# Router logits of an attention and mixture-of-experts kernel: the router's weights made stationary, in four column quarters

**Profiler page.** The page is one execution under the profiler, slowest core; times in us unless marked ns, Lnnn a source line. Parts: engine busy times, 40 slices in busy tenths (PEclk is TensorE's granted clock), DMA queues, the critical chain, the costliest instruction groups (busy, mean ns, idle before and its releaser), DMA issues.

```text
span 766.6 us, 18735 instructions
## 1 busy us (share of the span) xinstructions
PE 737.8 (96%) x4220; PEld 590.7 (77%) x4221; DVE 518.2 (68%) x1681; ACT 464.4 (61%) x1820; POOL 376.9 (49%) x373
## 2 busy tenths in 40 slices
PE   7988999999999999999999987999999999999997
PEld 5765777777777777776776677889999999999666
DVE  4854647475878858485869654566666666666798
ACT  2665777677786868676751414656666666666300
POOL 1002152325566666666467745766666666666300
PEclk9999999999999999999999999999999999999999
DMA  8811163323445454559937949987777777766997
GB/s 307 276 43 51 47 202 129 125 97 137 143 147 166 154 170 155 193 187 372 347 115 259 386 137 299 302 262 217 234 229 237 231 227 230 229 198 192 405 414 329
DMA packets 110063, 164.46 MB, mean 215 GB/s; under 512 B 11493, under 2 KB 94515, under 8 KB 108467
## 3 DMA queue, kind: packets, MB, share of 16 engines
q1 hardware_dynamic: 96127, 121.81, 49.0%
q0 software_dynamic: 13824, 41.96, 15.1%
q10 hardware_dynamic: 52, 0.01, 0.0%
HBM read 90.01 MB, written 78.97 MB: 220 GB/s over the span
## 4 chain that ended last, share of the span: by engine, by line
PE 75%; POOL 6%; issue 5%; DMA 4%; DVE 4%; ACT 3%; SPq 2%; ACTq 0%; DVEq 0%; POOLq 0%
PE psum L1844 17%; PE psum L1637 13%; PE psum L1725 12%; PE psum L1573 9%; PE psum L1851 8%; PE psum L1757 6%; POOL expert_lists L794 3%; PE psum L1772 2%; PE psum L1596 2%; ACT sm L954 2%; DMA xblk<-expert_lists 2%; PE psum L1683 2%; POOL sm L808 2%; PE psum L1611 1%; DMA expert_lists<-rows,slot 1%
## 5 line engine op out<-in xcount | busy, mean ns | idle before, releaser
L837 POOL DMA_INDIRECT y_d<-sm,yrow x160 | 154.0, 962 | 97.6 <-DVE yrow L1506 73.2
L1844 PE MATMUL psum<-xbT,w_now 128*128 128x128 f32 x1280 | 171.1, 277 | 0.5 <-DVE xbT L1499 0.3
L808 POOL TENSOR_TENSOR sm<-sm,sinv 128x1232 f32<-128x1232 f32 x32 | 71.9, 2248 | 184.3 <-DVE sinv L1168 184.3
L954 ACT ACTIVATE sm<-psum,nmax 128x77 f32<-128x77 f32 x512 | 157.9, 370 | 5.7 <-DVE nmax L1161 5.4
L1844 PEld LDWEIGHTS psum<-xbT,w_now 128*128 128x128 f32 x1280 | 156.6, 193 | 3.1 <-issue 1.9
L794 POOL DMA_INDIRECT expert_lists<-rows,slot x128 | 125.8, 983 | 59.8 <-issue 35.2
L1725 PE MATMUL psum<-big,pT 128*128 (+1 forms) x640 | 143.6, 379 | 0.0
L1637 PE MATMUL psum<-big,xnT 128*128 (+2 forms) x384 | 139.4, 513 | 0.0
L1725 PEld LDWEIGHTS psum<-big,pT 128*128 128x128 f32 x640 | 119.1, 190 | 14.9
L954 ACT ACTIVATION_READ_ACCUMULATOR sm<-psum,nmax 128x1 f32 x512 | 128.9, 252 | 0.0
L1637 PEld LDWEIGHTS psum<-big,xnT 128*128 128x128 f32 x384 | 70.8, 191 | 56.6 <-issue 51.1
(11 more groups left out here) (204 smaller groups left out, 980.3 us busy)
## 6 DMA issues: line engine op xcount, KB each, us to landing
xblk<-expert_lists SPq DMA_DIRECT2D x160, 160.0 KB
y_d<-zero SPq DMA_DIRECT2D x32, 512.0 KB, 4.0
big<-y_d SPq DMA_DIRECT2D x8, 2048.0 KB, 18.0
big<-in_L_ffn_W SPq DMA_DIRECT2D x16, 320.0 KB, 6.8
expert_lists<-expert_lists SPq DMA_DIRECT2D x32, 160.0 KB
xin<-in_x SPq DMA_DIRECT2D x36, 128.0 KB, 2.5
xres<-in_x SPq DMA_DIRECT2D x8, 512.0 KB, 5.6
x_d<-x SPq DMA_DIRECT2D x8, 512.0 KB, 3.1
```

The source lines that it names most:

```text
L808: pool.tensor_tensor(e3, e3, sinv[:, t % 2, :].unsqueeze(2).to_broadcast([P, NH, SK]), ALU.mult).then_inc(s["probs_ready"], 1)
L837: pool.indirect_dma_start(out=y_d, out_offset=bass.IndirectOffsetOnAxis(ap=yrow[:, q:q + 1], axis=0), in_=eo[:, q, :], in_offset=None).the ...
L954: last = nc.scalar.activation(sm[:, t % 2, h * SK:(h + 1) * SK], head_scores(h, h + 1), ACT.Exp, bias=nmax[:, t % 2, h:h + 1], accum_out=s ...
L1844: last = mm(bank(2 + q % 2)[:, i * P:(i + 1) * P], w_now[:, q % 2, i, k, :], xbT[:, q % 2, k, :], start=k == 0, stop=k == KC - 1)
```

**Starting point.**

| what | before |
|---|---|
| time, median of three runs | 770.14 us (769.39 to 770.85) |
| the profiled execution's own time | 768.39 us |
| its span | 766.6 us |
| PE busy | 737.8 us (96%) |
| DVE busy | 518.2 us (68%) |
| ACT busy | 464.4 us (61%) |
| POOL busy | 376.9 us (49%) |
| mean granted TensorE clock | 0.995 |
| share of PE in the chain that ended last | 75% |

**Computes.**

```python
x  = x + cross_attention(layernorm(x), ctx)        # 16 heads, 77 context rows, D = 256
xf = layernorm(x).reshape(T, 256)                  # T = 4096 tokens
scores = softmax(xf @ Wg)                          # Wg is 256 x 32: the router
weights, indices = top_k(scores, 4)                # four experts for each token
# each expert takes its tokens in order, up to a capacity; swiglu; weighted sum; plus the shared expert
```

**Patch.** For the seven groups inside the stage, the logits are made the other way round: `wg` is the stationary operand (32 columns) and the transposed tokens move through it (128 columns). Tile tt of the group writes its 32 logits to PSUM partitions 32 tt to 32 tt + 31, so that the four tiles lie in four column quarters of the array. ScalarE copies the result to `lT`, in the place of the copy to `logits`. One step later, behind the scores, TensorE transposes `lT` back into `m_ps`, from where VectorE reads directly. VectorE now takes the maxima of the scores ahead of the logits, and ScalarE takes the exponentials of the logits between the first six heads (HB = 6) and the other ten. The eighth group keeps the old path. Three semaphores are merged into others.

```diff
+            def make_lT():
+                for k in range(KC):
+                    for tt in range(TG):
+                        last = mm(m_ps[tt * E:(tt + 1) * E, 0:P], wg[:, k, :], xn2T[:, k, tt * P:(tt + 1) * P],
+                                  start=k == 0, stop=k == KC - 1)
+                return last
...  TensorE, step
+                if t == 1 and live(j2, p2):
+                    wait(pe, "lT_sbuf", num(j2, p2) + 1)
+                    transpose(m_ps[:, P:2 * P], lT[:, :]).then_inc(s["logits_psum"], 1)
                 if t == 2 and live(j2, p2):
                     wait(pe, "earlier_ready", num(j2, p2))
-                    wait(pe, "logits_sbuf", num(j2, p2) + 1)
+                    wait(pe, "lshifted", num(j2, p2) + 1)
                     wait(pe, "mask_ready", num(j2, p2) + 1)
...
                 if t == 0 and live(j2, p2):
                     wait(pe, "xn2T_sbuf", num(j2, p2) * 2 + 2)
-                    for tt in range(TG):
-                        last = make_logits(tt)
-                    last.then_inc(s["logits_psum"], 1)
+                    make_lT().then_inc(s["lT_psum"], 1)
...  ScalarE
+            def take_lT(jr, pr):
+                g = num(jr, pr)
+                wait(act, "logits_psum", g)
+                wait(act, "lT_psum", g + 1)
+                nc.scalar.activation(lT[:, :], m_ps[:, 0:P], ACT.Copy).then_inc(s["lT_sbuf"], 1)
...
-                if t == 1 and live(*g2):
+                routed = t == 1 and live(*g2)
+                if live(j, p):
+                    exp_scores(j, p, t, 0, HB if routed else NH)
+                if routed:
                     exp_logits(*g2)
-                if live(j, p):
-                    exp_scores(j, p, t)
+                if live(j, p) and routed:
+                    exp_scores(j, p, t, HB, NH)
...
                 if t == 0 and live(*g2):
-                    take_logits(*g2)
+                    take_lT(*g2)
...  VectorE
-            def shift_logits(jh, ph):
+            def shift_logits(jh, ph, of_last=False):
                 g = num(jh, ph)
-                wait(dve, "logits_sbuf", g + 1)
-                nc.vector.tensor_reduce(lmax[:, :], logits[:, :, :], AX, ALU.max).then_inc(s["lmax_ready"], 1)
+                if of_last:
+                    wait(dve, "logits_sbuf", 1)
+                else:
+                    wait(dve, "logits_psum", g + 1)
+                of = logits[:, :, :] if of_last else m_ps[:, P:2 * P].rearrange("p (t e) -> p t e", t=TG)
+                nc.vector.tensor_reduce(lmax[:, :], of, AX, ALU.max).then_inc(s["lmax_ready"], 1)
                 wait(dve, "lmax_ready", g + 1)
-                nc.vector.tensor_tensor(lexp[:, :, :], logits[:, :, :], over_e(lmax[:, :]), ALU.subtract
+                nc.vector.tensor_tensor(lexp[:, :, :], of, over_e(lmax[:, :]), ALU.subtract
                                         ).then_inc(s["lshifted"], 1)
...
-                if t == 1 and live(*g2):
-                    shift_logits(*g2)
                 if live(j, p):
                     maxima(j, p, t)
+                if t == 1 and live(*g2):
+                    shift_logits(*g2)
```

More of the change, by code:

```diff
@@ L211, in attention_moe_kernel @@
         logits = sb("logits", [P, TG, E], scope=p1)
+        lT = sb("lT", [P, P], scope=p1)
         lmax = sb("lmax", [P, TG], scope=p1)
@@ L278, in attention_moe_kernel @@
         s = {n: sem(n) for n in """consts_raw consts tables_raw
-            ld_ctx ld_bias ld_wq ld_wk ld_wk2 ld_wv ld_wo ld_bc ld_small weights ld_base zeroed filled dummy_filled
-            p0_psum p0_act p0_dve bo_h_ready bq_ready voT_padded wq_shift_ready wq_shifted
-            ln1_stats ln1_aggr ln1_step ln1_ready ln1g_ready pad_ready
+            ld_ctx ld_bias ld_wq ld_wk ld_wk2 ld_wv ld_wo ld_small weights ld_base zeroed filled dummy_filled
+            p0_psum p0_act p0_dve bo_h_ready bq_ready padded wq_shift_ready wq_shifted
+            ln1_stats ln1_aggr ln1_step ln1_ready ln1g_ready
             xn_ready xt_psum xnT_sbuf scores_psum nmax_ready exped inverted probs_ready
@@ L284, in attention_moe_kernel @@
             x2_stats mv3_ready ln3_step nmr3_ready rows_ready xn2T_psum xn2T_sbuf xn2T_stored
-            logits_psum logits_sbuf lmax_ready lshifted lexped lsum_ready linv_ready prob_ready top_ready topi_ready
+            lT_psum lT_sbuf logits_psum logits_sbuf lmax_ready lshifted lexped lsum_ready linv_ready prob_ready top_ready topi_ready
             topf_ready onehot_ready mask2_ready mask_ready gsum2_ready gsum_ready earlier_ready prefix_psum pos_sbuf base_ready
@@ L521, in _ @@
             for t_sb, v in ((gamma_b, gamma), (beta_b, beta)):
-                sp.dma_start(t_sb[:, :], v.partition_broadcast(P)).then_inc(s["ld_bc"], 16)
+                sp.dma_start(t_sb[:, :], v.partition_broadcast(P)).then_inc(s["ld_small"], 16)
             def load_experts(e0, e1, name):
@@ L786, in mark_tables @@
                 where(piece[:, 3:4], ALU.not_equal, -1.0, 1 - PIECES, 0, 1)
-                pool.wait_ge(s["ld_bc"], 32)
+                pool.wait_ge(s["ld_small"], 96)
             slots_due = counter(pool, "slot_ready", 3, 1)
@@ L929, in take_logits @@
                 g = num(jr, pr)
-                wait(act, "lshifted", g)
                 wait(act, "logits_psum", g + 1)
@@ L1126, in shift_wq @@
                                             ).then_inc(s["wq_shifted"], 1)
-            nc.vector.memset(voT[:, :, HK:HKP], 0.0).then_inc(s["voT_padded"], 1)
+            nc.vector.memset(voT[:, :, HK:HKP], 0.0).then_inc(s["padded"], 1)
             def norm1(half):
@@ L1201, in _ @@
                     dve.wait_ge(s["p0_psum"], number[q] + 1)
-                    nc.vector.memset(sm[:, :, HK:HKP], 0.0).then_inc(s["pad_ready"], 1)
+                    nc.vector.memset(sm[:, :, HK:HKP], 0.0).then_inc(s["padded"], 1)
             group_ln1(0, 1)
@@ L1370, in step @@
                     return
+                if live(j, p):
+                    maxima(j, p, t)
                 if t == 1 and live(*g2):
                     shift_logits(*g2)
-                if live(j, p):
-                    maxima(j, p, t)
                 if isinstance(j, int) and num(j, p) == 0:
@@ L1454, in _ @@
             add_shared(1)
-            shift_logits(*last_group)
+            shift_logits(*last_group, True)
             choose(*last_group)
@@ L1613, in product @@
                 _, d, b, c = q
-                pe.wait_ge(s["voT_padded"], 1)
+                pe.wait_ge(s["padded"], 1)
                 p0_moved(pe, *[("vo", d, h) for h in range(NH)])
@@ L1669, in _ @@
             phase0_over(pe)
-            pe.wait_ge(s["pad_ready"], 1)
-            pe.wait_ge(s["ld_small"], 64)
+            pe.wait_ge(s["padded"], 2)
+            pe.wait_ge(s["ld_small"], 96)
             transpose_probs(0, 0, 0)
```

**Forecast.** TensorE was taken to bound the stage: per group 1.97 us of logits removed, 1.05 us added with the transpose, so 0.9 us saved, 6.4 us in all, giving 763.7 us, 8 times in 10 between 759.0 and 769.3 us.

**Outcome.** New time over old: 0.9922, so faster.

| what | before | after |
|---|---|---|
| time, median of seven runs | 769.49 us (766.22 to 770.85) | 763.52 us (758.98 to 765.63) |
| ratio, with its 95% interval | | 0.9922 (0.9898 to 0.9946) |
| the profiled execution's own time | 768.39 us | 764.71 us |
| its span | 766.6 us | 762.9 us |
| PE busy | 737.8 us (96%) | 731.3 us (96%) |

The kernel is 0.8% faster; the interval of the ratio puts the gain between 4.2 and 7.8 us.

What follows compares the result with a forecast made beforehand.

Steps and rivals of the forecast that it cites:

- TensorE bounds the stage, so its saving counts seven times: Attention stage, 140 to 405 us: TensorE otherwise runs without a gap, so the span loses what its stream loses, seven times.
- the 2.2 and 1.1 us that the prediction named: TensorE's two largest waits between 140 and 405 us, both at the L1573 transposes.
- Products on different parts of the array overlap: Router logits on TensorE: overlap inferred from half-row products of 308 columns, 0.190 us each where 0.245 us were due.
- an overlap with one neighbour: Sixteen logit records, each overlapping the next column quarter's: some nine times 0.10, 0.9 us; 1.05 us with the transpose.
- all four quarters at once: Logit records in all four column quarters together: about 1.4 us saved a group, kernel at 760 us.
- The 1.97 us removed: TensorE, per group: the old sixteen router logit records, about 0.123 us each for 32 moving columns, go away.
- The chain behind it has slack: Behind the logits: mask ready at 242.7 us, wanted at 244.9 us; the exponential now waits about 2 us for six heads.
- The feared hold-up of VectorE's subtraction: Late subtraction held up, mask misses 2.2 us slack, TensorE waits over 1 us a group: about 772 us; slower 0.12.
- the way through ScalarE at nothing: ScalarE's copy of the logits to `lT`: counted as no new copy on ScalarE.

**Why the prediction was right, and where its terms were off.**

The main cause: with the four tiles of a group in four column quarters of the array, sixteen matmul records of router logits take TensorE 0.58 us instead of 1.81 us, and in most of this stage TensorE's time is time of the kernel. With all else of the change left in place, but every product written to one and the same quarter, the records took 1.86 us and the kernel 770.84 us beside 769.55 us for the kernel before: the whole gain was gone.

- *TensorE bounds the stage, so its saving counts seven times.* Right for five groups, not shown for two. Between 140 and 405 us TensorE waited 3.9 us in all before the change: the 2.2 and 1.1 us that the prediction named, and 0.6 us for `xn2T` that it left out. In five of the seven distances from one group's logits to the next one's, 1.0 to 1.1 us are gone in every trace of a kernel with the four quarters; between the fourth group's logits and the sixth's, where TensorE waits for other engines, they are not always (last point). VectorE and ScalarE did their work of this step in another order after the change, and that order alone moved nothing that can be measured: 770.69 us beside 770.24 us, ratio 1.0003 (0.9973 to 1.0033).
- *Products on different parts of the array overlap.* Right in kind, inferred from products on half the array's rows that ran at 0.190 us where 0.245 us were due. The size was off. The prediction took an overlap with one neighbour, nine record times, 0.9 us for the sixteen; measured were 0.58 us, in four waves of four records. That is its other case, all four quarters at once, which it priced at 760 us. With the transpose of 0.11 us (0.13 predicted) the saving is 1.12 us a group, not 0.9, so 7.8 us if it counted in all seven groups, not 6.4.
- *The 1.97 us removed.* A little too large: it reaches to the end of the last record, and the next product starts 1.81 us after the first.
- *The chain behind it has slack.* Right for the mask: it is ready at 240.35 us and TensorE asks for it at 242.98 us, although the logits' exponential now waits for six heads. The feared hold-up of VectorE's subtraction did not come: all eight took 0.29 us, where the kernel before had one of 5.3 us. But the prediction put the way through ScalarE at nothing: TensorE waits 0.27 and 0.46 us for the copy `lT` in two of the groups.
- *What was missing: groups where the saving is not time.* Between the fifth group's logits and the sixth's the profiled execution took 46.90 us instead of 44.61. TensorE waited 1.92 us for ScalarE's rows instead of 0.61, and twenty records behind that took 5.85 us instead of 4.48, at a mean granted clock of 0.78 for 6 us. ScalarE waits there for a scatter to land, and that varies between the traces: 4.7 to 5.7 us from the end of its issue beside the loads of expert weights, 3.8 and 4.0 us with those loads left out. In every kernel with the new order of VectorE and ScalarE, TensorE asks for the rows 4.8 us after that issue, before the change 5.35 us. With the new order alone it waited 2.06 us, so the wait is not the price of a shorter stream on TensorE. The clock does not follow from the wait alone either: it stayed at 1.00 behind those 2.06 us, and with one quarter it fell behind a wait of 1.18 us. What made it fall was not tried.

So 763.7 us were predicted and 763.52 us measured in part by luck, with two errors against each other: the saving a group was taken too small, and it was counted in all seven groups. Five groups gave 5.4 us. What the other two gave differs between single traces: 1.2 us lost from the kernel before to the changed one, 0.9 us gained with the two loops of the products exchanged, 0.6 us gained with the loads left out of both kernels. How much it is in a usual run stays open; the 6.0 us between the medians and the 7.8 us of the full sum lie both in the interval of 4.2 to 7.8 us.

**What to carry to other kernels.**

Where a product has few output columns, say 32 of 128, look at the pace of its records: 0.11 us each for 32 moving columns means that the moving columns do not set the time. (The full-width stationary operand is the likely reason; a fixed cost of each record would look the same, and no run here tells them apart.) Make the narrow operand the stationary one and give four independent products to four column quarters (output partitions 0, 32, 64, 96); what it costs is a transpose back, here 0.11 us against 1.23 us saved, and in two of the seven groups a wait for the copy in front of it (0.27 and 0.46 us). Swapping the operands without the quarters is worth nothing: 1.86 us instead of 1.81. Count the saving as time only where the engine bounds the stage, group by group: here five groups kept it, and in the two where TensorE waits for other engines the traces show no sure gain.

**What the hardware showed that was not expected.**

- With four column quarters, four records of one form start within about 20 ns, and waves follow 0.11 to 0.13 us apart at a granted clock of 1.00; the same records in one quarter follow one by one, 0.11 us apart. The gain in these sixteen records is 1.86 / 0.58 = 3.2. The Trainium skill, "TensorE: Matmul & The Clock Gate", section "Part 3: Packing small matmuls — row/col tiling", gives a speedup of 2.38 for three column tiles with 512 moving columns; the trace agrees in kind, with four tiles, 128 moving columns and float32.
- The order in the program does not matter for it: with the products of one quarter next to each other the sixteen records took 0.60 us. The Trainium skill says in the same section of that page that matmuls start and end strictly in program order. Strictly in order, with 0.11 us between records of one quarter, they would need some 13 steps of 0.11 us, 1.4 us; so this case does not bear the rule out, unless the instructions were reordered before they came to the engine, which the trace does not tell.
- VectorE's subtraction of the row maximum, 128x128, took 0.29 to 5.3 us (median 1.4) with the logits in SBUF and 0.29 us in all seven groups with the logits in PSUM. With the new order but the logits in SBUF it still took up to 3.0 us, so the order alone does not end it. In the group shown the operation on `ln1g`, which now follows it, took 1.88 us after the change and 0.15 us before, so part of the hold-up moved on. What holds VectorE up was not tried, and none of TensorE's waits in the kernel before, between 140 and 405 us, was for this subtraction.
